# One of 27 row gathers in every second group: from one GpSimd indirect DMA to 128 single-row DMAs of SyncE

## The diff under test

In the odd groups 1, 3, ..., 55 of each layer, the last chunk of the last triple is fetched by SyncE: 128 DMAs of one row (two pieces of 512 bytes) into a buffer of its own, `far_rows`. SyncE reads the row numbers, 16 bits each and 32 at a time, into registers. It begins a group's fetch when the last triple of the even group before the pair has been taken. TensorE has two branches for the last triple. ACT now issues the loads of the node tiles, with a tile number kept in the group's row of `meta`.

```diff
+FETCHED = GROUPS // 2 - 1
+HALF = P // 2
+LOADS = 32
...
+        far_src = sb("far_src", [1, FETCHED * P], i32)
+        far_idx = sb("far_idx", [1, FETCHED * P], mybir.dt.uint16)
+        far_rows = sb("far_rows", [P, D], fp32)
...
 (SyncE)
+            sp.dma_start(far_src[:, :].rearrange("o (g e) -> o g e", e=P),
+                         full_groups[1::2, TPG * TE - P:TPG * TE].unsqueeze(0)).then_inc(far_src_loaded, 16)
...
+            sp.wait_ge(far_idx_ready, 1)
             for layer in range(L):
                 if layer == 0:
                     sp.wait_ge(first_stored, 16 * XCHUNKS)
                 else:
+                    sp.wait_ge(out_ready, layer * GROUPS)
                     sp.wait_ge(stored, 16 * TILES * layer + 16)
-
-                def load_tile(g, tile):
-                    sp.wait_ge(xT_ps_ready, layer * GROUPS + g + 1)
-                    sp.sem_inc(sp_mark, 1)
-                    sp.dma_start(x_tile[:, :], tables[layer % 2][ds(tile * P, P), :]).then_inc(x_tile_loaded, 16)
-
-                with sp.Fori(0, TILES) as g:
-                    load_tile(g, g)
-                with sp.Fori(TILES, GROUPS) as g:
-                    load_tile(g, TILES - 1)
-                if layer < L - 1:
-                    sp.wait_ge(out_ready, (layer + 1) * GROUPS)
-                    sp.wait_ge(stored, 16 * TILES * (layer + 1) + 16)
-                    load_weights(layer + 1)
+                    load_weights(layer)
+                with sp.Fori(0, FETCHED) as i:
+
+                    sp.wait_ge(onehot_ready, i * (2 * TPG) + (layer * TRIPLES + AHEAD))
                     sp.sem_inc(sp_mark, 1)
+                    for q in range(P // LOADS):
+                        _, nodes = nc.values_load_multi_w_load_instructions(
+                            far_idx[0:1, ds(i * P + q * LOADS, LOADS)], engines=[SP], min_val=0, max_val=N - 1,
+                            skip_runtime_bounds_check_because="sources are nodes")
+                        for m in range(LOADS):
+                            p = q * LOADS + m
+                            sp.dma_start(far_rows[p:p + 1, :].rearrange("o (a b) -> o a b", a=2),
+                                         tables[layer % 2][ds(nodes[m], 1), :].rearrange("o (a b) -> o a b", a=2)
+                                         ).then_inc(far_fetched[layer][p // HALF], 16)
...
 (GpSimd)
+            pool.wait_ge(far_src_loaded, 16)
+            pool.tensor_copy(far_idx[:, :], far_src[:, :]).then_inc(far_idx_ready, 1)
             pool.wait_ge(idx_ready, 1)
...
-                        for j in range(CH):
+                        for j in range(CH - 1 if g % 2 and k == TPG - 1 else CH):
                             s = (k * CH + j) * D
                             pool.indirect_dma_start(
...
 (TensorE, a triple of a group)
                     pe.wait_ge(onehot_ready, n + 1)
+                    pe.wait_ge(agg_added, n + 1)
+                    pe.sem_inc(pe_mark, 1)
                     if k < TPG - 1:
                         pe.wait_ge(gathered[k], gg * (16 * CH) + 16 * CH)
+                        pe.sem_inc(pe_mark, 1)
+                        products(seg[k % 3], onehot[:, k % AHEAD, :, :], k).then_inc(seg_ready, 1)
+                        extra_products(layer, k, more)
                     else:
...
+                        before = layer * 16 * ((GROUPS - 1) * CH - FETCHED)
+                        with pe.If((g & 1) > 0):
+
+                            with pe.If(g < GROUPS - 1):
+                                pe.wait_ge(gathered[k], g * (16 * CH - 8) + (before + 16 * CH - 8))
+                                for h in range(2):
+                                    pe.wait_ge(far_fetched[layer][h], g * (8 * HALF) + 8 * HALF)
+                                pe.sem_inc(pe_mark, 1)
+                            products(seg[k % 3], onehot[:, k % AHEAD, :, :], k, True).then_inc(seg_ready, 1)
+                            extra_products(layer, k, more, True)
...
 (ACT, a group)
                 nc.scalar.copy(xT[:, :, :], xT_ps).then_inc(xT_ready, 1)
+
+                tile = act.value_load(meta_row[0:1, ds(g * META + (TPG + 3), 1)], min_val=0, max_val=TILES - 1)
+                act.dma_start(x_tile[:, :], tables[layer % 2][ds(tile * P, P), :]).then_inc(x_tile_loaded, 16)
```

More of the change, by code:

```diff
@@ L27 @@
 NO_TYPE = 1 << 17
-META = 12
+META = 13
 XC = 6
@@ L32 @@
 LOG_EPS = 1e-8
-assert TRIPLES == FULL_TRIPLES + 2 and 0 < TAIL < TE and BLOCKS == FULL_BLOCKS + 1 and TILES == XC * XCHUNKS + 1
+FETCHED = GROUPS // 2 - 1
+HALF = P // 2
+LOADS = 32
+assert GROUPS == 2 * FETCHED + 2 and TRIPLES == FULL_TRIPLES + 2 and 0 < TAIL < TE and BLOCKS == FULL_BLOCKS + 1 and TILES == XC * XCHUNKS + 1
 assert WIN * R == P and GROUPS > TILES
@@ L42, in gnn_ffn @@
     AX = mybir.AxisListType.X
-    DVE = mybir.EngineType.DVE
+    DVE, SP = mybir.EngineType.DVE, mybir.EngineType.SP
     ds = bass.ds
@@ L199, in gnn_ffn @@
         gathered = [sem(f"gathered{k}") for k in range(TPG)]
+        far_src_loaded = sem("far_src_loaded")
+        far_idx_ready = sem("far_idx_ready")
+        far_fetched = [[sem(f"far_fetched{l}_{h}") for h in range(2)] for l in range(L)]
         onehot_ready = sem("onehot_ready")
@@ L268, in _ @@
             sp.dma_start(x_in[0:LAST_ROWS, TILES - 1, :], x[(TILES - 1) * P:N, :]).then_inc(x_loaded[-1], 16)
+            full_groups = src[0:(GROUPS - 2) * TPG * TE].rearrange("(g e) -> g e", e=TPG * TE)
+            sp.dma_start(far_src[:, :].rearrange("o (g e) -> o g e", e=P),
+                         full_groups[1::2, TPG * TE - P:TPG * TE].unsqueeze(0)).then_inc(far_src_loaded, 16)
             sp.dma_start(bias_bc[:, :, :], gnn_bias.unsqueeze(0).to_broadcast([P, L, D])).then_inc(biases_loaded, 16)
@@ L373, in _, with products @@
             pe.reg_mov(extras, 0)
-            def products(to, hot, k):
+            def products(to, hot, k, far=False):
                 for h in range(KH):
@@ L379, in products, with extra_products @@
                         s = (k * CH + j) * D + h * P
-                        last = nc.tensor.matmul(to[:, h, :], rows[:, s:s + P], hot[:, j, :], start=(j == 0), stop=(j == CH - 1))
+                        of = far_rows[:, h * P:(h + 1) * P] if far and j == CH - 1 else rows[:, s:s + P]
+                        last = nc.tensor.matmul(to[:, h, :], of, hot[:, j, :], start=(j == 0), stop=(j == CH - 1))
                 return last
-            def extra_products(layer, k, more):
+            def extra_products(layer, k, more, far=False):
                 with pe.If(more > 0):
@@ L390, in extra_products @@
                             pe.sem_inc(pe_mark, 1)
-                            products(extra_ps, onehot_x, k).then_inc(seg_x_ready, 1)
+                            products(extra_ps, onehot_x, k, far).then_inc(seg_x_ready, 1)
                             pe.wait_ge(sums_x_ready, done + 1)
@@ L398, in extra_products, with turn @@
                             pe.reg_add(extras, extras, 1)
-            def turn(gg):
-                pe.wait_ge(x_tile_loaded, gg * 16 + 16)
+            def turn(layer, g):
+                gg = g + layer * GROUPS
+                pe.wait_ge(x_tile_loaded, g * 16 + (layer * 16 * (GROUPS + 1) + 16))
                 pe.wait_ge(root_used, gg + 1)
@@ L414, in group @@
                     pe.wait_ge(onehot_ready, n + 1)
+                    pe.wait_ge(agg_added, n + 1)
+                    pe.sem_inc(pe_mark, 1)
                     if k < TPG - 1:
                         pe.wait_ge(gathered[k], gg * (16 * CH) + 16 * CH)
-                    else:
-                        with pe.If(g < GROUPS - 1):
-                            pe.wait_ge(gathered[k], g * (16 * CH) + (layer * (GROUPS - 1) * (16 * CH) + 16 * CH))
-                            pe.sem_inc(pe_mark, 1)
[L422 to L425, removed]
+                        pe.sem_inc(pe_mark, 1)
+                        products(seg[k % 3], onehot[:, k % AHEAD, :, :], k).then_inc(seg_ready, 1)
+                        extra_products(layer, k, more)
+                    else:
+                        before = layer * 16 * ((GROUPS - 1) * CH - FETCHED)
[7 more added lines that the diff above has]
+                            extra_products(layer, k, more, True)
+                            pe.sem_inc(pe_mark, 1)
+                        with pe.Else():
+                            pe.wait_ge(gathered[k], g * (16 * CH - 8) + (before + 16 * CH))
+                            pe.sem_inc(pe_mark, 1)
+                            products(seg[k % 3], onehot[:, k % AHEAD, :, :], k).then_inc(seg_ready, 1)
+                            extra_products(layer, k, more)
+                            pe.sem_inc(pe_mark, 1)
                     if k == TPG // 2:
-                        turn(gg)
+                        turn(layer, g)
                 pe.wait_ge(root_loaded, 16 * (layer + 1))
@@ L538, in _ @@
             act.wait_ge(ends_loaded, 16)
+            act.wait_ge(meta_loaded, 16)
```

(9 more changed lines are left out.)

## The computation

```python
x = x + gnn(layernorm(x))            # three layers of:
#   xr  = einsum('nd,rde->rne', x, W_rel[l]);  msg = xr[edge_type, src]
#   x   = relu(segment_sum(msg, dst) + x @ W_root[l] + bias[l])
x = x + ffn(layernorm(x))            # sign(sgn(x) @ sgn(w).T) * exp(log(|x| @ |w|.T)) + bias
```

## The kernel as it stood

| | us |
|---|---|
| median of 3 runs | 6049.52 (6049.06 to 6050.1) |
| the profiled execution's own time | 6049.59 |
| its span in the trace | 6047.5 |
| TensorE matmuls busy | 4314.2 (71%) |
| GpSimd busy | 4473.4 (74%) |
| DVE busy | 1953.9 (32%) |
| ACT busy | 633.9 (10%) |
| mean granted TensorE clock | 0.881 of full speed |

### Profiler output for the unedited kernel

How to read it: one execution, slowest core, us unless ns; L and a number is a source line. 1 busy time by engine, 2 the same in 40 slices (tenths; PEclk the granted TensorE clock), 3 DMA queues, 4 the chain that set the end, 5 groups by cost and what they waited for, 6 DMA issues and landing times.

```text
span 6047.5 us, 92210 instructions
## 1 busy us (share of the span) xinstructions
PE 4314.2 (71%) x25951; PEld 3867.5 (64%) x25952; DVE 1953.9 (32%) x4692; ACT 633.9 (10%) x866; POOL 4473.4 (74%) x4719
## 2 busy tenths in 40 slices
PE   4767777777677677767767767767777777777777
PEld 3666666666666566666666666666666666666666
DVE  4222222222222222222222222223334344434433
ACT  3000000000010010000101010001111111111111
POOL 4777777777777677777777777767777777777775
PEclk9898888989988998898898898888888888888888
DMA  6333333333333333333333333333334333334333
GB/s 182 113 110 113 111 112 112 111 113 111 112 112 112 114 112 112 110 113 111 112 111 113 111 111 113 111 115 114 113 114 115 112 115 115 114 113 115 115 112 86
DMA packets 300939, 687.22 MB, mean 114 GB/s; under 512 B 81772, under 2 KB 150705, under 8 KB 300882
## 3 DMA queue, kind: packets, MB, share of 16 engines
q0 software_dynamic: 225200, 614.91, 35.5%
q1 hardware_dynamic: 47422, 46.01, 2.6%
q10 hardware_dynamic: 28260, 25.77, 1.3%
HBM read 660.68 MB, written 25.68 MB: 113 GB/s over the span
## 4 chain that ended last, share of the span: by engine, by line
POOL 35%; PE 28%; issue 18%; DVEq 8%; DVE 6%; DMA 3%; ACT 1%; SPq 0%; ACTq 0%; POOLq 0%
POOL rows L364 35%; PE bank L440 13%; PE bank L380 11%; DMA rows<-node_table,idx 3%; PE bank L432 2%; PE bank L493 2%; DVEq L769 1%; DVE onehot L717 1%; DVEq L772 1%; DVEq L773 1%; DVEq L774 1%; DVEq L802 1%; DVEq L801 1%; PE bank L489 1%; DVE acc L797 1%
## 5 line engine op out<-in xcount | busy, mean ns | idle before, releaser
L364 POOL DMA_INDIRECT rows<-node_table,idx x4689 | 4462.5, 952 | 1506.6 <-issue 1395.5
L380 PE MATMUL bank<-onehot,rows 128*128 128x128 f32 x18792 | 2674.2, 306 | 1319.1 <-issue 555.5
L380 PEld LDWEIGHTS bank<-onehot,rows 128*128 128x128 f32 x18792 | 2539.9, 218 | 1454.8 <-issue 1447.4
L783 DVE TENSOR_TENSOR agg<-bank,agg 128x256 f32 x1566 | 661.6, 422 | 2537.6 <-PE bank L380 1976.3
L440 PE MATMUL bank<-wrel,agg 128*128 128x256 f32 x5568 | 1258.6, 384 | 96.1 <-issue 95.3
L440 PEld LDWEIGHTS bank<-wrel,agg 128*128 128x128 f32 x5568 | 1055.4, 192 | 309.9 <-issue 171.5
L717 DVE TENSOR_TENSOR onehot<-bank,key 128x384 f32<-128x384 f32 x1569 | 865.7, 552 | 1.3 <-issue 1.3
L547 ACT COPY agg<-zero_col 128x2304 f32<-128x2304 f32 x174 | 367.3, 2111 | 3392.2 <-PE bank L440 3392.2
L796 DVE SCALAR_TENSOR_TENSOR acc<-bank,in_first,acc 128x256 f32 x174 | 84.1, 484 | 1260.0 <-PE bank L440 1260.0
L544 ACT COPY xT<-bank 128x256 f32<-128x256 f32 x174 | 64.7, 372 | 1679.2 <-PE bank L406 1679.2
L432 PE MATMUL bank<-wroot,xT 128*128 128x256 f32 x696 | 226.2, 458 | 0.0
(11 more groups left out here) (130 smaller groups left out, 650.3 us busy)
## 6 DMA issues: line engine op xcount, KB each, us to landing
rows<-node_table,idx POOLq DMA_INDIRECT x4689
x_tile<-node_table SPq DMA_DIRECT2D x174, 128.0 KB, 2.2
node_table<-new_x ACTq DMA_DIRECT2D x98, 128.0 KB, 1.9
x_in<-in_x_dram SPq DMA_DIRECT2D x8, 768.0 KB, 11.6
wrel<-in_L_gnn_W_rel_dram SPq DMA_DIRECT2D x6, 1024.0 KB, 9.5
xres<-in_x_dram ACTq DMA_DIRECT2D x48, 128.0 KB
out_dram<-res ACTq DMA_DIRECT2D x48, 128.0 KB
node_table<-x_in SPq DMA_DIRECT2D x7, 768.0 KB, 3.7
```

The lines of the kernel that those rows point to most:

```text
L364: pool.indirect_dma_start(rows[:, s:s + D], None, tables[layer % 2], bass.IndirectOffsetOnAxis(ap=idx[:, g * TPG + k, j:j + 1], axis=0),). ...
L380: last = nc.tensor.matmul(to[:, h, :], rows[:, s:s + P], hot[:, j, :], start=(j == 0), stop=(j == CH - 1))
L783: nc.vector.tensor_tensor(window, seg[k % 3].rearrange("p h (r w) -> p h r w", r=R), window, ALU.add).then_inc(agg_added, 1)
```

## On the chip

The edit cost 24.9% of the run time.

| | us |
|---|---|
| median after, 8 runs | 7552.65 (7551.7 to 7557.46) |
| median before, 8 runs on the same chip | 6047.98 (6045.57 to 6050.1) |
| ratio | 1.249, 95% interval 1.2476 to 1.2503 |
| the profiled execution's own time | 7558.0 |
| its span in the trace | 7555.9 |

The change made the kernel 1505 us slower. Three lines answer to those of before. The first, from part 5 of the page after, stands beside the earlier trace rows; the other two, GpSimd's waits over the whole span (total us, times, longest us), beside the earlier trace rows.

What follows compares the result with a forecast made beforehand. The prediction took GpSimd's gather issue as the bound, provided SyncE's fetch stayed under 66.3 us a pair: 6049.5 - 105 (84 gathers x 1.25) + 5 for thinner slack = 5949 us, range 5925 to 6080.

Steps and rivals of the forecast that it cites:

- That GpSimd's gathers set the pace before: Steady part of each layer: GpSimd's issuing of gathers sets the pace, 4689 indirect DMAs at 1.25 us each.
- That SyncE's time decides: SyncE's fetch of 128 rows per pair: the condition, estimated at 54 to 63 us, under 66.3.
- the 66.3 us that GpSimd needs for a pair: GpSimd's chain, pair of groups: falls from 54 gathers (67.5 us) to 53 (66.3 us).
- the strongest way to the other side: SyncE's fetch: a row costing 0.50 us makes a pair 73 us, adding 460 us, about 6510 us; slower overall 0.23.
- A row fetched by SyncE in 0.35 to 0.42 us: SyncE's single-row DMAs with register arithmetic for the address: 0.35 to 0.42 us each, 45 to 54 us for 128.
- Landing of the last row, its product and the handshake at 5 us: End of each SyncE fetch: landing, product and handshake add 5 us a pair.
- The four register loads at about 4 us: SyncE's fetch for each pair: four register loads add about 4 us in all.
- "slower": Whole kernel: the outcome that the change makes it slower, given a chance of 0.23.
- That 105 us come off the end if nothing else is longer: GpSimd's chain, three layers: 84 gathers fewer at 1.25 us, issued back to back, take 105 us off the end.
- the prediction allowed 5 us: Group ends and last layer: 5 us added to the forecast for thinner slack.
- ACT's loads of the node tiles as off the path: Node tile issued by ACT: off the path, with no time added for it.

## Looking back

### Why the prediction was wrong

The main cause of the measured 1505 us: one fetch of 128 rows by SyncE, of which each pair of groups needs one, took 85.8 us from its start to the start of the next, while GpSimd issues the other 53 gathers in 66.6 us, and TensorE waits for both. Of the 85.8 us, four loads of 32 registers took 26.5 us, at 207 ns a register. With the same row numbers read as 32-bit words from a second buffer in place of 16-bit ones, and nothing else changed, a load fell from 6.63 to 2.03 us, the fetches' distance to 67.8 us, and the kernel from 7552.65 to 6109.33 us.

**That GpSimd's gathers set the pace before: right for two layers, too much for the third.** In the first two layers they were issued nearly back to back, 1.255 us each, and taking 28 away brought 31 us a layer where SyncE only issued two block DMAs a pair. The third layer took 1977 us already before, against 1960 us, and there fewer gathers brought 4 us at most, in the kernel with rows of 64 bytes for a group's numbers.

**That SyncE's time decides: right.** The prediction made it the condition that SyncE stays under the 66.3 us that GpSimd needs for a pair, and named SyncE as the strongest way to the other side. SyncE did pass it, but not by the way named, a row at 0.50 us: it was the register loads.

**A row fetched by SyncE in 0.35 to 0.42 us: right, at the upper end.** The rows took 0.42 us: 37 + 29 + 225 ns of register arithmetic and the DMA, and 0.13 us between instructions; 54 us for 128.

**Landing of the last row, its product and the handshake at 5 us: right.** From the end of the loads and rows to the next fetch it was 85.8 - 80.5 = 5.3 us.

**The four register loads at about 4 us: the step that failed.** They took 26.5 us. Put into the prediction's sum with its upper price for a row, they give 54 + 26.5 + 5 = 85.5 us a pair, close to the measured 85.8 us, and 84 pairs x (85.5 - 67.5) = 1512 us more than the 67.5 us that it took a pair to need before. The 4 us came from no row. The trace before had a load of nine registers by DVE at 0.85 us beside loads of one at 0.30 us. That is 0.07 us for each further register, so that even a fast load of 32 would be estimated near 2.4 us and four near 10 us. That puts SyncE at 60 to 69 us for rows at 0.35 to 0.42 us, and at the upper end, where the rows were in fact, that is past the limit of 66.3 us: "slower" deserved more than its chance of 0.23. The loads as written took some 17 us a pair more than even that. The Trainium skill, in "Runtime: NRT & Kernel Launch", section "Instruction fetch mechanics", gives about 200 ns a register for register loads, even in bulk, in speaking of the loads that the runtime puts in at launch. The 16-bit loads here, from a buffer in SBUF, agree, at 207 ns; the 32-bit loads do not, at 64 ns, and the measurement decides. By that page's figure four loads would be estimated at 4 x 32 x 0.2 = 26 us.

**That 105 us come off the end if nothing else is longer: wrong as well, hidden under the first.** The prediction took off 84 gathers at 1.25 us. With SyncE's fetch cut to two block DMAs a pair, which leaves out the right rows, the kernel took 6030.85 us, 19 us less than before. One part was lost to the row of numbers that grew from 48 to 52 bytes a group: it made DVE's load of nine registers take 2.07 us (median) in place of 0.85 us. Alone in the kernel before, it cost 44 us (6099.63 against 6056.1 us), nearly all in the third layer, where DVE and TensorE also do the last stage. With rows of 64 bytes the block variant took 5989.39 us against 6056.1 us. That leaves 105 - 67 = 38 us, where the prediction allowed 5 us. Some 31 us of them are in the third layer: after the end of a tile a group takes 35.2 us on TensorE and DVE against 33.3 us on GpSimd, and 35.1 us in the kernel before, so fewer gathers cannot help there (1973 us in place of 1977 us). The other 8 us are in the first two layers, where a gather took 1.257 us in place of 1.255 us; why is open.

**ACT's loads of the node tiles as off the path: nothing speaks against it.** They were also in the kernels that beat the time before; they were not tried alone.

The mean granted clock of TensorE was lower, 0.782 against 0.881, with TensorE busy 57% of the span against 71%. It is not what made the pace: SyncE's instructions alone fill 80.5 of the 85.8 us.

Left open: whether the change can be made to pay. With the row numbers read as 32-bit words it took 6109.33 us, and of the 60 us above the time before most lies in the third layer (2041 against 1977 us). A row of 64 bytes for each group's numbers would, by the 44 us above, bring that kernel to an estimated 6065 us, and a second buffer for the fetched rows would take up to 5.3 us of handshake off SyncE's chain; neither was tried with it. That a misplaced start made the 16-bit loads slow, as it did DVE's loads of nine words, is ruled out by the kernel's own layout: the 16-bit buffer lies right behind the 32-bit one, which is 14336 = 224 x 64 bytes long, and the loads from both begin at multiples of 64 bytes of their buffer, so against any boundary up to 64 bytes the two are placed alike. What differs is the width of the numbers.

### What to carry to other kernels

Work moved to an idle engine has a pace of its own: add up every instruction of one round there, register loads included, and take each term from a row, for a term without one was the term that sank this sum. When the gap to the limit is a few microseconds in 66, a step without a measured price is worth a good share of the chances. And look at each stage by itself before an issue saved is counted in full: here two layers paid and the third was already held by others.

### What the runs showed of the hardware

- A load of registers is priced by its form. 32 registers from 16-bit numbers took 6.63 us (207 ns each), the same from 32-bit words 2.03 us (64 ns each), both on SyncE, with the starts of the loads placed alike up to 64 bytes. On DVE nine 32-bit registers took 0.85 us where the nine words began at a multiple of 16 bytes and 2.07 to 2.57 us elsewhere; one register took 0.30 us (median) in rows of either width.
- So a table from which an engine loads registers was worth padding: rows of 48 or 64 bytes gave 0.85 us in every group, rows of 52 bytes in every fourth.
- SyncE issues one-row DMAs with an address from a register every 0.42 us, of which the DMA itself is 0.225 us; 128 of them a pair slowed GpSimd's gathers no more than two block DMAs did (0.956 us a gather in both, 0.952 us before).
